# Moving the transfers of the expert weights within a recurrence of 64 steps and into the stage behind it

### Which function is being tuned?

```python
def body(acc, p):
    wf1, ws1, hf1, mg1, bb1, wf2, ws2, hf2, mg2, bb2, ge = p
    W1 = wf1 + mg1 * ws1 + hf1
    h = jnp.square(jnp.maximum(flat_x @ W1 + bb1, 0.0))
    W2 = wf2 + mg2 * ws2 + hf2
    y = h @ W2 + bb2
    return (acc + ge[:, None] * y, None)
```

```python
def step(carry, ins):
    W, bb = carry
    q, k, v, e = ins
    Z = jnp.einsum('bhd,bhde->bhe', k, W) + bb[:, :, 0, :]
    g = _ln_l2_grad(Z, v - k, ttt_g, ttt_b)
    e4 = e[:, :, None, None]
    Wn = W - e4 * (k[..., :, None] * g[..., None, :])
    bn = bb - e4 * g[:, :, None, :]
    ...
```

### What does the change do?

The transfers of the expert weights are issued at other places. The 768 + 2 x 192 KB adds of `h_fast1` and `w_fast1` that stood ahead of step 0 and behind step 3 are issued one by one in steps 1, 2 and 3 of blocks 1, 2 and 3. The loads of `w_slow2` (576 KB each), one in every other step of blocks 0 and 1 before, are issued in steps 1 and 2 of blocks 0 to 3, and ScalarE waits for the first four of them at step 16 and for all eight at step 40. The adds of `w_fast2` (576 KB each) are issued in steps 1 and 3 of blocks 4 to 7, seven of them, and the eighth behind tile 0 of the output stage; those of `h_fast2` are all issued in the output stage, one behind each of tiles 2 to 9. The bytes, the number of transfers and their sizes stay as they are.

```diff
--- before.py
+++ after.py
@@ -457,16 +457,22 @@
                                 w0h[:, h, :].unsqueeze(1).broadcast_to([HD, 32, HD])).then_inc(gw_rep, 1)
             eng.wait_ge(gw_rep, 3)
 
-            def add_w1(c, n):
+            def add_w1_part(c, n, part):
                 w = io["L0_ffn_" + n][2 * c:2 * c + 2]
-                if n == "w_fast1":
-                    eng.wait_ge(w_sc, 6 * (c + 1))
+                if part == 0:
+                    if n == "w_fast1":
+                        eng.wait_ge(w_sc, 6 * (c + 1))
+                    else:
+                        eng.wait_ge(w_acc, 16 * 3 * (2 * c + 1))
+                    eng.dma_start(w1[:, 2 * c:2 * c + 2, 0:HID], w[:, 0:P, :].rearrange("e p n -> p e n"), accum_op=ALU.add).then_inc(w_acc, 16)
                 else:
-                    eng.wait_ge(w_acc, 16 * 3 * (2 * c + 1))
-                eng.dma_start(w1[:, 2 * c:2 * c + 2, 0:HID], w[:, 0:P, :].rearrange("e p n -> p e n"), accum_op=ALU.add).then_inc(w_acc, 16)
-                for m in range(2):
+                    m = part - 1
                     eng.dma_start(w1[KB * m:KB * (m + 1), 2 * c:2 * c + 2, HID:WE],
                                   w[:, P:D, HH * m:HH * (m + 1)].rearrange("e p n -> p e n"), accum_op=ALU.add).then_inc(w_acc, 16)
+
+            def add_w1(c, n):
+                for part in range(3):
+                    add_w1_part(c, n, part)
 
             for i in range(NT):
                 if i == NT // 2:
@@ -494,12 +500,8 @@
 
 
 
-            add_w1(2, "h_fast1")
-            add_w1(3, "w_fast1")
-
-            def add_w2(c, n, half):
-                e = 2 * c + half
-                eng.wait_ge(w_sc, 24 + 6 * (c + 1))
+            def add_w2(e, n):
+                eng.wait_ge(w_sc, 24 + 3 * (e + 1))
                 eng.dma_start(w2[:, e, :, :], io["L0_ffn_" + n][e].rearrange("(k p) d -> p k d", p=P), accum_op=ALU.add).then_inc(w_acc, 16)
 
             for t in range(S):
@@ -515,18 +517,15 @@
                                       M2[:, t % 2, :].unsqueeze(1).broadcast_to([R, n, HD]),
                                       MY[:, t % 2, BLK + first:2 * BLK].unsqueeze(2).broadcast_to([R, n, HD]),
                                       ALU.mult).then_inc(prb_out, 1)
-                if t == 3:
-                    add_w1(3, "h_fast1")
-                for c in range(3):
-                    for half in range(2):
-                        if t == 12 * c + 30 + half:
-                            add_w2(c, "w_fast2", half)
-                        if t == 12 * c + 36 + half:
-                            if half == 0:
-                                eng.wait_ge(w_acc, 16 * (24 + 4 * c + 2))
-                            add_w2(c, "h_fast2", half)
-            for half in range(2):
-                add_w2(3, "w_fast2", half)
+                if i in (1, 2, 3):
+                    if J == 1:
+                        add_w1_part(2, "h_fast1", i - 1)
+                    if J == 2:
+                        add_w1_part(3, "w_fast1", i - 1)
+                    if J == 3:
+                        add_w1_part(3, "h_fast1", i - 1)
+                if J >= 4 and (i == 1 or i == 3 and J < NB - 1):
+                    add_w2(2 * (J - 4) + i // 2, "w_fast2")
 
 
             def y_tile(i):
@@ -542,10 +541,12 @@
 
             for i in range(NT):
                 y_tile(i)
-                if i == 5:
-                    eng.wait_ge(w_acc, 16 * 38)
-                    for half in range(2):
-                        add_w2(3, "h_fast2", half)
+                if i == 0:
+                    add_w2(E - 1, "w_fast2")
+                if i == 2:
+                    eng.wait_ge(w_acc, 16 * (24 + E))
+                if 2 <= i < E + 2:
+                    add_w2(i - 2, "h_fast2")
 
 
             eng.wait_ge(zq_done, NT)
@@ -700,8 +701,9 @@
                     spread(J + 1, SP1, SP2)
                 if t % BLK == 7 and J < NB - 1:
                     spread(J + 1, SP2, BLK)
-                if t < 2 * E and t % 2 == 0:
-                    eng.dma_start(w2[:, t // 2, :, :], io["L0_ffn_w_slow2"][t // 2].rearrange("(k p) d -> p k d", p=P)).then_inc(w2_in, 16)
+                if t % BLK in (1, 2) and J < E // 2:
+                    e = 2 * J + t % BLK - 1
+                    eng.dma_start(w2[:, e, :, :], io["L0_ffn_w_slow2"][e].rearrange("(k p) d -> p k d", p=P)).then_inc(w2_in, 16)
 
             eng.wait_ge(m2_out, S)
             eng.wait_ge(grp_done, grp_count(S - 3))
@@ -1206,6 +1208,8 @@
                     far_evac(J + 1, EVAC.index(i))
                 if t >= 16 and t % 2 == 0:
                     if t == 16:
+                        eng.wait_ge(w2_in, 16 * 4)
+                    if t == 40:
                         eng.wait_ge(w2_in, 16 * E)
                     scale_w2((t - 16) // 2)
                 eng.wait_ge(m2_out, t + 1)
```

### What did one profiled run look like?

The page is one execution under the profiler, slowest core; times in us unless marked ns, Lnnn a source line. Parts: engine busy times, 40 slices in busy tenths (PEclk is TensorE's granted clock), DMA queues, the critical chain, the costliest instruction groups (busy, mean ns, idle before and its releaser), DMA issues.

```text
span 702.9 us, 14885 instructions
## 1 busy us (share of the span) xinstructions
PE 545.7 (78%) x4424; PEld 392.6 (56%) x4425; DVE 386.9 (55%) x1498; ACT 348.8 (50%) x1169; POOL 270.0 (38%) x274
## 2 busy tenths in 40 slices
PE   6958999983187879488763589861689999999992
PEld 5724555560043444244332367751588999999981
DVE  5871433440355577566776378969444555555540
ACT  3633443450355588576786467750144444444441
POOL 0030314420542234443643344504255556555642
PEclk9969898885578899988995697985799999999997
DMA  4390367985796300543567843232122332233223
GB/s 131 85 297 4 80 101 110 192 148 77 101 193 161 91 14 19 87 69 61 88 101 112 192 69 79 60 114 81 31 33 48 52 50 47 47 52 52 45 41 106
DMA packets 91019, 61.84 MB, mean 88 GB/s; under 512 B 41951, under 2 KB 86480, under 8 KB 90928
## 3 DMA queue, kind: packets, MB, share of 16 engines
q0 software_dynamic: 24512, 27.83, 25.3%
q1 hardware_dynamic: 66448, 33.31, 20.2%
HBM read 43.92 MB, written 15.60 MB: 85 GB/s over the span
## 4 chain that ended last, share of the span: by engine, by line
PE 32%; DVE 10%; DMA 9%; issue 4%; ACT 3%; SPq 2%; POOL 1%; POOLq 0%; DVEq 0%; ACTq 0%
PE bank L1076 10%; PE bank L1060 7%; PE bank L1065 4%; DMA acc_d<-arena,idx 3%; DMA arena<-Gst 3%; PE bank L866 2%; PE bank L936 2%; DMA arena<-arena 2%; PE bank L926 1%; PE bank L1051 1%; DVE arena L1690 1%; SPq L660 1%; DMA arena<-xn_d,idx 1%; DMA PRS<-in_L_attn_b_up 1%; PE bank L960 1%
## 5 line engine op out<-in xcount | busy, mean ns | idle before, releaser
L514 POOL TENSOR_TENSOR PRS<-M,MY 96x512 f32<-96x512 f32 (+1 forms) x56 | 61.7, 1166 | 94.5 <-DVE M L1499 85.3
L591 POOL DMA_INDIRECT acc_d<-arena,idx x39 | 62.7, 1608 | 80.9 <-DVE arena L1734 68.6
L1076 PE MATMUL bank<-arena 128*128 x468 | 85.4, 332 | 3.2 <-issue 1.8
L936 PE MATMUL bank<-PRS,ident 128*96 128x512 f32 (+1 forms) x112 | 67.2, 687 | 20.2 <-POOL PRS L514 19.2
L1076 PEld LDWEIGHTS bank<-arena 128*128 128x128 f32 x468 | 75.0, 190 | 7.8 <-issue 6.6
L1719 DVE TENSOR_TENSOR arena<-bank,b1c 128x384 f32<-128x384 f32 x78 | 39.8, 552 | 55.5 <-PE bank L1065 55.5
L926 PE MATMUL bank<-PRS,ident 128*96 128x384 f32 (+5 forms) x96 | 37.0, 473 | 34.4 <-DVE PRS L1479 34.4
L1060 PE MATMUL bank<-arena 128*128 128x128 f32 x468 | 60.0, 279 | 1.4 <-DVE arena L1719 0.9
L1060 PEld LDWEIGHTS bank<-arena 128*128 128x128 f32 x468 | 58.4, 195 | 2.0 <-DVE arena L1719 1.1
L1281 ACT ACTIVATE arena<-bank 128x256 f32<-128x256 f32 x39 | 15.0, 383 | 85.9 <-PE bank L1052 85.9
L866 PEld LDWEIGHTS bank<-arena 64*32 64x32 f32 (+6 forms) x1536 | 33.2, 117 | 35.4 <-issue 18.1
(11 more groups left out here) (317 smaller groups left out, 1283.6 us busy)
## 6 DMA issues: line engine op xcount, KB each, us to landing
arena<-in_L_ffn_w_slow SPq DMA_DIRECT2D x8, 576.0 KB, 5.4
arena<-in_L_ffn_w_fast POOLq DMA_DIRECT2D x8, 576.0 KB, 7.4
arena<-in_L_ffn_h_fast POOLq DMA_DIRECT2D x8, 576.0 KB, 7.0
arena<-in_L_ffn_w_slow SPq DMA_DIRECT2D x4, 768.0 KB, 8.8
arena<-in_L_ffn_w_fast POOLq DMA_DIRECT2D x4, 768.0 KB, 13.0
arena<-in_L_ffn_h_fast POOLq DMA_DIRECT2D x4, 768.0 KB, 8.3
arena<-in_L_ffn_w_slow SPq DMA_DIRECT2D x8, 192.0 KB, 9.2
hmix_d<-arena SPq DMA_DIRECT2D x1, 1536.0 KB, 16.3
```

The source lines that it names most:

```text
L514: eng.tensor_tensor(PR[t % 2][0:R, BLK - 2:BLK - 2 + n, :], M2[:, t % 2, :].unsqueeze(1).broadcast_to([R, n, HD]), MY[:, t % 2, BLK + firs ...
L591: eng.indirect_dma_start(out=acc_d, out_offset=IndirectOffsetOnAxis(ap=idx[:, s:s + 1], axis=0), in_=YO[s % 4], in_offset=None, compute_op ...
L936: mm = eng.matmul(bank[(J + 1) % 2][0:R, HD * first:], ident[:, 0:R], PR[t % 2][:, BLK - 2:2 * BLK - 2 - first, :], start=False, stop=Fals ...
L1076: mm = eng.matmul(bank[7][:, 0:D], HT2[:, P * c:P * (c + 1)], W2[:, ds(e * (KH * D) + D * c, D)], start=c == 0, stop=c == KH - 1)
```

### What were the times without the change?

| what | before |
|---|---|
| time, median of 3 (range) | 711.91 us (708.88 to 714.7) |
| profiled execution, its own time | 704.61 us |
| span of the profile | 702.9 us |
| busy TensorE matmul / VectorE / ScalarE / GpSimd | 545.7 / 386.9 / 348.8 / 270.0 us |
| queue q0, issued by GpSimd | 27.83 MB, 25.3% of the DMA engines' span |
| queue q1, issued by SyncE | 33.31 MB, 20.2% |
| share of DMA busy, 240 to 280 us | 0.13 |
| share of DMA busy, 280 to 320, 320 to 360, 360 to 400 us | 0.50, 0.52, 0.87 |

### Did it help?

Run time went down by 4.6%.

The changed kernel takes 678.88 us (median of 4, 673.79 to 681.31) against 710.39 us before (median of 4, 706.91 to 714.7). The ratio is 0.9537, with a 95% interval of 0.9488 to 0.9585: 4.6% faster, 31.5 us by the medians. The forecast was 699 us, with a range of 686 to 714 us. A ratio here compares the fast runs of both kernels and a median takes in all runs, and the profile of each experiment, but for that with `w_slow2` moved, is of the slowest run of its kernel.

What follows compares the result with a forecast made beforehand. The prediction took the latency of the recurrent chain to bound the kernel where the change acts. Its terms, 19 - 4 - 9 + 6 + 1, gave 13 us gained and a forecast of 699 us, range 686 to 714 us.

Steps and rivals of the forecast that it cites:

- Second half of the recurrence, 19 us gained less 4: Four chain waits for stores and spreads, 30.2 us, fall to about 2.8 us each; step 3 adds cost 4 us back.
- Blocks 1 to 3, 9 us lost: Recurrence: 2.3 MB of transfers per block take 15 us, up to step 7, so spreads wait some 3 us per block.
- Block 0 and the wait at step 16, 6 us gained: Recurrence: block 0 and the wait for the scaled load at step 16 are relieved by about 6 us, an estimate.
- Output stage, 1 us gained: The 6.31 us stall of the second add goes; nine adds instead of four and slower tile fetches cost 5 us.
- The rival, 724 us: Output stage: each of eight adds stands until the one before landed, 29 us, about 724 us; chance of slower 0.16.

### Why was the prediction wrong?

The direction was right, the size was not: 13 us were forecast and 31.5 us came, outside the range. Term by term:

- **Second half of the recurrence, 19 us gained less 4: right.** The prediction took four landings of small transfers in the chain of waits, 30.2 us together, and left each 2.8 us. Blocks 4 to 7 became 14.8 us shorter (97.3 to 82.5), 12.7 us with the adds of `w_fast2` and `h_fast2` moved alone. With the whole change but the adds in the late steps of their blocks, 13.1 us came back in one profile, of the longest of four executions; by the ratios of the times that kernel lost some 15 us in all its blocks together. The reading of single rows was looser than its sum: a DMA row in the chain of waits is the time from issue to landing, of which the reader may have waited for the last part only. The row of 9.43 us stood for a ScalarE wait of 2.3 us, and the one of 8.36 us for a step that was 7.4 us longer than after the change, part of it 48 matmuls at 1.2 GHz.
- **Blocks 1 to 3, 9 us lost: wrong.** This step failed: the prediction let the spreads of these blocks wait for a burst of background transfers. 2.3 MB for each block were said to last until step 7 and to hold the spreads (the small transfers that carry earlier blocks' sums into the next block) back by 3 us each. The blocks became 5.4 us shorter (69.6 to 64.2). Of that, 4.4 us is the wait for the loads at step 16, so the traffic itself cost about nothing: the last steps of blocks 2 and 3 took 3.25 and 3.50 us instead of 2.5, and that of block 1 2.58 us. The burst in block 1, a block that begins at 209.9 us, did last until step 7, as was said, from 217 to 228 us at 143 to 317 GB/s; but no single line's waits for spreads or stores in one of these blocks add up to more than 1.8 us. A store in block 3 needed 10.6 us to land, at no cost but a ScalarE wait of 1.2 us, since the products of earlier blocks read the stores only at the next block's start.
- **Block 0 and the wait at step 16, 6 us gained: the same direction, far too small.** This term was mis-sized, and it is the largest miss. It is 16.6 us: 11.7 us in block 0 and 4.9 us in block 2. The larger part of block 0 is not contention, but the time GpSimd spends on issuing. In the kernel before, it issued six adds in a row ahead of step 0, 6.4 us during which it could not make its product of step 0. TensorE waited 4.7 us for that product, and its clock, at 0.50 (1.2 GHz) since the recurrence began, stayed there until 200 us, so that step 2 took 9.9 us, beside 3.6 us after the change. With these adds moved alone, step 2 took 4.9 us and block 0 went from 34.5 to 25.8 us; with the six adds left there but nearly without bytes step 2 took 9.8 us, block 0 stayed at 33.0 us and the kernel at 0.9991 of before. The last step of block 0 is contention: it took 6.2 us before, 3.4 us with the head adds nearly without bytes and 2.5 us after the change. The prediction counted what the transfers do to other transfers and left out that their issue is an instruction on an engine that has a place in the recurrent chain.
- **Output stage, 1 us gained: near, for another reason.** It was said that the stall of 6.31 us, read as that of the second of two adds issued together, would go and nine adds would cost 5 us. The stall is still there (8.67 us), though no two adds of this stage are issued together any more: in all eight profiles of this study it stands in front of the last of the 40 adds that GpSimd issues, 5.7 to 8.7 us long. The tile fetches, which as a median land in 4.6 us instead of 1.9 us, hold GpSimd for 4.2 us. Yet from the last step's start to the first constants of the routing stage it is 71.1 us after and 70.4 us before. What GpSimd loses there is caught up: in both kernels the last tiles come 3.8 us apart, however late the ones before them were.
- **The rival, 724 us:** eight adds in the output stage were to stand until the one before had landed (712 - 13 + 29 is 728 us, or 722 with the stall of 6.31 us taken off; the 724 is not worked out). Seven of the eight were issued 3.3 us apart with no stall, and only the last stood for 8.67 us.

**The main cause** of the 31.5 us is that the recurrence no longer stands still in three places: in block 0, behind the adds issued in a row by GpSimd ahead of it (8.7 us with these moved alone, 5.0 of it in step 2), at the stores and spreads around the starts of blocks 4 and 5, which shared the DMA engines with adds issued in the steps just before (14.8 us, 12.7 with these adds moved alone, and 13.1 us come back with late adds), and at the wait for eight loads at step 16 (4.4 us with the wait split alone). What took the last 3 us off block 0 is not shown: with the loads and the wait changed alone, block 0 became 0.7 us shorter and blocks 0 to 3 together 7.0 us, 2.6 us beyond that wait. The parts measured alone give 9.3, 12.7 and 12.0 us by their medians, 34 us together, beside 31.5 us for the whole; the interval of each is 6 to 8 us wide to either side, so that the sum agrees is no proof that nothing is counted twice.

Two rules of the Trainium skill bear on this. Its page "Perfetto Trace Analysis" ("DMA Instruction — SWDGE (GPSIMD)") says that the time shown for a transfer issued by GpSimd is that of writing the descriptors, not of moving the data. The trace agrees: without nearly all bytes the issues took 1.20 us and 2.47 us, as with them. The page "DMA: Bandwidth & Descriptors" ("Issuing engines are not separate DMA queues") says that transfers from different engines end up on the same 16 DMA engines and interleave. Here the 24 KB stores that SyncE issued between 287 and 292 us, amid adds issued by GpSimd, landed in 5.9 to 8.4 us, where those between 281 and 287 us took 2.5 us.

**Open:** what the single stall of 6 to 9 us in front of the last add in the output stage is. It does not go with the place of the add in the output stage, since it stood in front of the 40th and last of them in every order; with late adds a second one, of 2.7 us, stood in front of the 30th. Open is also why the spreads of blocks 1 to 3 hardly suffered from a burst that reached into them, and why TensorE's clock rose 8 us after the recurrence began with the whole change and 13 us after with the head adds moved alone.

### What carries over to other kernels?

Where a serial loop leaves gaps, give each background transfer a phase: issue it just after the loop has read what it stored, one to a gap of the issuing engine, so that it is over before the next small transfer that someone waits for. Price such a transfer twice, once for what its bytes do to the small transfers around it and once for the issue itself, when the issuing engine also computes for the loop. And have a wait ask only for the part of the data that is needed next.

### What did the runs show that was not expected?

- Issuing an accumulating transfer costs GpSimd 1.20 us for 256 rows of 16 columns, 1.21 us for 256 rows of 768 columns and 1.45 us for the 576 KB of `w_fast2`. GpSimd is idle for about 1.5 us in a step, so one fits and six do not.
- A store can be late by 8 us and cost 1 us at most: those issued between 260 and 274 us, in block 3 of the changed kernel, took 2.9 to 10.6 us to land, its last step took 3.5 us instead of 2.5, and the block was 21.7 us long beside 20.9 to 22.0 us of others.
- A stop of TensorE is paid twice. In block 4 of the kernel before, after 6 us of standing the granted clock was 0.50, and 48 matmuls took 1.93 us instead of 1.02 us, at a point where the chain went through them.
- The start of the recurrence moved between 179 and 192 us from one profiled execution to another, with the same work before it. The cause was not sought; it is 13 us, over a third of what the whole change brought, and single executions of two kernels cannot be compared by their spans here.
